# Eight experts of an FFN computed transposed, in 512-token steps and f32r passes, beside a test-time-training attention

## Chip, cores and metric

One Trainium2 chip, all 8 cores, one batch row of 1024 tokens on each; no core talks to another. The time is the device time of the slowest core in microseconds (us). The kernel before is run again beside every kernel that is compared with it.

## What is computed

Per row of x (1024 tokens, 128 channels): a layernorm, then x plus an attention part plus an FFN part.

```python
xn = layernorm(x)
# attention: 16 heads of 64, chunks of 64 tokens, a scan over chunks
q, k = silu(xn @ Wq.T), silu(xn @ Wk.T);  v = xn @ Wv.T
p_q = softmax(q @ W_in);   o = p_q @ W_out          # per chunk and head
p   = softmax(k @ W_in);   a = v @ W_out.T
g_z = -(p * a - p * sum(p * a))
W_in  = wi * W_in  - li * (k.T @ g_z);  W_out = wo * W_out - lo * (-p.T @ v)
attn = o @ Wo.T
# FFN: 8 experts, 128 -> 512 -> 128, gates from a softmax cut at top-p 0.8
h = relu(xn @ W1[e] + b1[e]);  y = h @ W2[e] + b2[e]
ffn = sum_e gate[:, e] * y_e
out = x + attn + ffn
```

## The kernel before

**Slots.** The scan has 16 chunks and 4 groups of heads (quads), which gives 64 units. The program of each engine is written out by hand as 66 slots (`for slot in range(SLOTS)`); slot s starts unit s and carries on the units s-1 and s-2. All engines run through their own list in order and meet at semaphores. TensorE's list for a slot is: map and z products of unit s (b_zm), the a products of unit s-1 and the gradients of unit s-2 (b_ag), in two slots of eight an `attend` (b_y; slots 6 and 8 of each eight), three transposes of unit s-1 (two for kv, one of pz), a part of the q/k or v projection of later tokens (slots 3 to 50: q and k in odd slots, v in even ones), and last the FFN's work. Unit s goes on from z: VectorE takes the maximum (nmax), ScalarE four exponentials (ez) with the copy p_tok of unit s-1 between the second and the third and the copy out_map behind the fourth, VectorE the reciprocal (erec), GpSimd the product pz. pz of unit s is transposed by TensorE in slot s+1.

**FFN work before.** Tokens go in steps of 256. `up(i)` makes two of the four 128-row parts of h, in three float32r passes each (high times high, high times the low rest of x, low weights times high x), six products of 256 columns into b_up; ScalarE's `relu` writes them to hbuf. `down(i)` makes 128 tokens of y with four plain f32 products (h as the stationary side) into b_exp; VectorE's `add_expert` multiplies by the gate, one number per partition, and adds to res. There are 64 ups. `ups_at(slot)` gives one up a slot from slot 3 on and two in slots 61 to 63; `down(i)` follows its up by two in the order of ups, and waits for h_ready. W1 is split into a high and a low part while it arrives (`split_hi` on ScalarE, `split_lo` on GpSimd, slots 1 to 8); W2 is loaded whole as f32.

**GpSimd's list for a slot**: decay of the states for unit s-1, pz of unit s, in slots 4 and 29 three steps of the gates, then split_lo. **VectorE's**: nmax of unit s, kv, pa_tok, states, g_tok, erec, silu of a q/k projection, and small steps of the layernorm and gates of the second half of the tokens in named places (LN_AT, RATE_AT, GATES_AT). **ScalarE's** ends with `relu`.

Operations made by the helpers `mm` and `mm3` all have line 608; they are told apart by their tiles.

Of the kernel before, what the change touches and what calls it, by code (L numbers as in the profile page):

```python
# [11 lines left out]
P = 128  # L12
# [7 lines left out]
def build(nc, x, wqT, wkT, wvT, w1, w2, b2, front_pack, row_pack, state_pack, woT, out):  # L20
# [17 lines left out]
    GC = GTOK // CHUNK  # L38
    PARTS = ((0, 2), (2, GT), (GT, TILES))
# [5 lines left out]
    with ctx:  # L45
# [13 lines left out]
        w1_s = [sb("w1_hi", [P, E, F], F32R), sb("w1_lo", [P, E, F], F32R)]  # L59
        w2_s = sb("w2_s", [P, E, FT, D])  # L60
# [46 lines left out]
        gate = sb("gate", [P, TILES, E])  # L107
# [23 lines left out]
        hbuf = sb("hbuf", [P, 2, FT, TOK])  # L131
# [19 lines left out]
        split_load = [sem(f"split_load{n}") for n in range(6 + E)]  # L151
# [41 lines left out]
        y_mm = sem("y_mm")  # L193
        y_used = sem("y_used")

# [34 lines left out]
        SPLIT += [(w1[e], [t[:, e] for t in w1_s]) for e in range(E)]  # L230
        QKV_SPLITS = 6
        VECTOR_SPLITS = 1
# [51 lines left out]
        GUESS_SLOT = 12
        POOL_GATES_SLOT, POOL_GATE_LINKS = (4, 29), (6, 7, 8)

        SIDE_READ_BY = [(rates_ready, 1), (rates_ready, 1), (tanh_lr_ready, 2), (rates_ready, 2)]
# [10 lines left out]
        def y_bank(i):  # L298

            return b_up if i == UPS - 1 else b_exp  # L300
# [23 lines left out]

        def ffn_of(i):

            return i // (2 * E), i // 2 % E, i % 2
# [13 lines left out]
        def _(eng):  # L341
# [32 lines left out]
            for n in range(LANDED + RING, len(SPLIT)):  # L374
                load_weights(n)
# [777 lines left out]
```

## Time and profile before

| | |
|---|---|
| median of 3 runs | 280.42 us (280.32 to 281.91) |
| profiled execution: time | 279.6 us |
| its span on the slowest core (core 5) | 277.7 us |
| spans of the 8 cores | 274.6 to 277.7 us |
| mean granted clock of TensorE | 0.988 to 1.000 |
| busy on the slowest core: TensorE, ScalarE, VectorE, GpSimd | 261.0, 198.8, 181.3, 100.6 us |

The span runs from the first to the last instruction; the execution's time is 1.9 us more. Times in the rows are in us from the span's start unless ns is written. PE is TensorE's products, PEld its weight loads, ACT ScalarE, DVE VectorE, POOL GpSimd, SPq the issuing of DMAs. A busy TensorE is modelled: products overlap in the pipeline, so the distance from one start to the next, which the chain of waits gives, is what a product costs, and not its own duration.

### The profile page before, as it was taken

The page shows a single profiled execution, that of the slowest core. Times are in us where ns is not written, and L with a number is a line of the kernel's source. Part 1 is how long each engine was busy: PE and PEld are TensorE (multiplying, and loading weights), DVE is VectorE, ACT ScalarE, POOL GpSimd, SP SyncE. Part 2 cuts the span into 40 slices and gives each one's busy share as a digit, 9 for nine tenths or more (in the row PEclk, how much of TensorE's full clock was granted, in tenths as well). Part 3 has the DMA queues.
Part 4 walks back from the last instruction along what each step waited for, and adds up shares of the span by engine and source line. Part 5 has one row for each costly group of instructions (what it writes and reads, how often), then busy time and mean ns, then how long its engine had stood idle before and what let it go on. Part 6 is the DMA issues. An engine that isn't in the chain of part 4 may idle for free.

```text
span 277.7 us, 11108 instructions; the slowest of 8 cores (274.6 to 277.7 us)
## 1 busy us (share of the span) xinstructions
PE 261.0 (94%) x4168; PEld 237.6 (86%) x4168; DVE 181.3 (65%) x786; ACT 198.8 (72%) x862; POOL 100.6 (36%) x152
## 2 busy tenths in 40 slices
PE   4759688999999999999999999999999999999996
PEld 3438587899999989999989989999999999999995
DVE  3714778758867868666678657677767677667422
ACT  2745888878877788667877767677767777777761
POOL 3432559554422323232254223223333234224210
PEclk9968999999999999999999999999999999999999
DMA  6998002200000000000000000000000000000000
GB/s 179 230 283 251 3 2 78 78 2 5 4 2 2 4 4 19 2 6 4 0 5 1 2 4 13 10 4 2 4 2 4 2 2 22 5 2 2 4 2 19
DMA packets 7876, 8.82 MB, mean 32 GB/s; under 512 B 2632, under 2 KB 4880, under 8 KB 7824
## 3 DMA queue, kind: packets, MB, share of 16 engines
q1 hardware_dynamic: 7600, 7.87, 10.5%
q8 instruction: 34, 0.56, 0.8%
q10 hardware_dynamic: 224, 0.24, 0.3%
q14 instruction: 18, 0.15, 0.2%
HBM read 7.59 MB, written 0.52 MB: 29 GB/s over the span
## 4 chain that ended last, share of the span: by engine, by line
PE 87%; ACT 3%; SPq 3%; DMA 3%; DVE 2%; issue 1%; DVEq 0%
PE b_exp L608 21%; PE b_up L608 15%; PE b_zm L608 14%; PE b_proj L608 11%; PE b_y L608 8%; PE b_ag L608 7%; PE b_ag L824 5%; DMA wo_s<-in_woT 3%; PE b_ag L828 2%; PE b_ag L825 2%; SPq L360 2%; ACT ez L530 2%; SPq L350 1%; DVE nmax L1037 0%; DVE qkT L989 0%
## 5 line engine op out<-in xcount | busy, mean ns | idle before, releaser
L530 ACT ACTIVATE ez<-b_zm,nmax 128x64 f32<-128x64 f32 x256 | 78.7, 319 | 50.6 <-DVE nmax L1037 50.5
L438 POOL TENSOR_TENSOR pz<-ez,erec 128x256 f32<-128x256 f32 x64 | 39.6, 618 | 125.7 <-DVE erec L1082 125.6
L608 PE MATMUL b_exp<-w_s,hbuf 128*128 128x128 f32 x504 | 66.9, 275 | 0.2 <-issue 0.2
L608 PEld LDWEIGHTS b_exp<-w_s,hbuf 128*128 128x128 f32 x504 | 61.6, 191 | 0.8 <-issue 0.6
L1037 DVE TENSOR_REDUCE nmax<-b_zm 128x4 f32<-128x256 f32 x64 | 27.1, 424 | 43.7 <-PE b_zm L608 43.5
L530 ACT ACTIVATION_READ_ACCUMULATOR ez<-b_zm,nmax 128x1 f32 x256 | 53.6, 209 | 0.0
L524 ACT ACTIVATE hbuf<-b_up,front_s 128x256 f32<-128x256 f32 x112 | 48.9, 513 | 0.7 <-PE b_up L608 0.7
L429 POOL TENSOR_TENSOR states<-states,rates 128x256 f32<-128x256 f32 x60 | 37.5, 625 | 27.2 <-PE b_ag L608 25.2
L1052 DVE TENSOR_TENSOR kv<-b_ag,rates 128x256 f32<-128x256 f32 x60 | 25.4, 424 | 17.9 <-PE b_ag L825 15.6
L608 PE MATMUL b_zm<-wo_s,states 64*64 64x128 f32 x512 | 29.0, 296 | 7.4 <-DMA wo_s<-in_woT 3.6
L608 PE MATMUL b_up<-xnT_hi,w_hi 128*128 128x256 f32 x112 | 32.5, 290 | 0.0
L608 PE MATMUL b_up<-xnT_hi,w_lo 128*128 128x256 f32 x112 | 31.5, 281 | 0.0
L608 PE MATMUL b_up<-xnT_lo,w_hi 128*128 128x256 f32 x112 | 31.3, 280 | 0.0
L1059 DVE CUSTOM_DVE_ANT_0 pa_tok<-b_ag,p_tok 128x64 f32<-128x64 f32 x120 | 22.1, 222 | 11.6 <-ACT p_tok L561 11.5
L1076 DVE SCALAR_TENSOR_TENSOR g_tok<-b_ag,s_tok,p_tok 128x64 f32<-128x64 f32 x120 | 28.2, 276 | 0.0
L608 PEld LDWEIGHTS b_zm<-wo_s,states 64*64 64x64 f32 x512 | 13.7, 132 | 15.4 <-issue 4.7
L608 PE MATMUL b_zm<-qkT,states 64*64 64x128 f32 x512 | 26.1, 271 | 0.0
L569 ACT ACTIVATE out_map<-b_zm 128x256 f32<-128x256 f32 x64 | 25.9, 405 | 0.0
L1071 DVE TENSOR_TENSOR states<-states,b_ag 128x256 f32<-128x256 f32 x60 | 25.0, 416 | 0.0
L561 ACT ACTIVATE p_tok<-b_ag 128x128 f32<-128x128 f32 x60 | 16.7, 278 | 10.9 <-PE b_ag L828 10.9
L1004 DVE SCALAR_TENSOR_TENSOR res<-b_exp,gate,res 128x128 f32<-128x128 f32 x63 | 21.6, 342 | 3.0 <-PE b_exp L608 2.9
L989 DVE SCALAR_TENSOR_TENSOR qkT<-tanh_s,b_proj 128x512 f32<-128x512 f32 x28 | 19.2, 685 | 4.7 <-ACT tanh_s L503 4.7
(152 smaller groups left out, 611.6 us busy)
## 6 DMA issues: line engine op xcount, KB each, us to landing
raw_ring<-in_w SPq DMA_DIRECT2D x6, 256.0 KB, 2.7
res<-in_x SPq DMA_DIRECT2D x2, 256.0 KB, 4.3
qkT<-in_wqT SPq DMA_DIRECT2D x2, 256.0 KB, 5.1
qkT<-in_wkT SPq DMA_DIRECT2D x2, 256.0 KB, 5.4
qkT<-in_wvT SPq DMA_DIRECT2D x2, 256.0 KB, 6.2
states<-in_state_pack SPq DMA_DIRECT2D x8, 64.0 KB, 5.0
wo_s<-in_woT SPq DMA_DIRECT2D x1, 512.0 KB, 7.2
qkT<-in_w SPq DMA_DIRECT2D x2, 256.0 KB, 8.3
```

What stands on the lines that cost most here:

```text
L429: eng.tensor_tensor(states[:, 0:2, bs], states[:, 0:2, bs], wd_s[:, :, bs, step * SC + c].unsqueeze(3).broadcast_to([P, 2, 2, CHUNK]), ALU ...
L438: eng.tensor_tensor(pz[:, r // QUADS % 2, r % QUADS], ez[:, r % 2], erec[:, r % 2].unsqueeze(2).broadcast_to([P, 4, CHUNK]), ALU.mult).the ...
L524: op = eng.activation(hbuf[:, e % 2, ft], up_bank(i)[:, n * TOK:(n + 1) * TOK], ACT.Relu, bias=b1_s[:, e * FT + ft:e * FT + ft + 1])
L530: return eng.activation(ez[:, r % 2, n], z_ps[:, n % 2, n // 2], ACT.Exp, bias=nmax[:, r % 2, n:n + 1], accum_out=esum[:, r % 2, n:n + 1])
L569: eng.activation(out_map[:, odd, 2 * k:2 * k + 2], map_ps, ACT.Copy).then_inc(map_ready, 1)
L608: return eng.matmul(o, a, b, start=start, stop=stop, **kw)
L1004: eng.scalar_tensor_tensor(res[:, tile], y_bank(i)[:, 0:D], gate[:, tile, e:e + 1], res[:, tile], ALU.mult, ALU.add).then_inc(y_used, 1)
L1037: eng.tensor_reduce(nmax[:, r % 2].rearrange("p (a b) -> p b a", b=2), z_ps, AX.X, ALU.max, negate=True)\
L1052: eng.tensor_tensor(kv[:, r % 2].rearrange("p a s d -> p (a s) d"), kv_ps.rearrange("p (a d) -> p a d", d=CHUNK), lr_s[:, k, :, step * SC ...
L1059: op = eng.tensor_tensor_reduce(out=pa_tok[:, h], in0=a_ps[:, h], in1=p_tok[:, r % 2, h], scale=1.0, scalar=0.0, op0=ALU.mult, op1=ALU.add ...
L1071: eng.tensor_tensor(blocks, blocks, grad_ps.rearrange("p h i d -> p i h d"), ALU.add).then_inc(state_ready, 1)
L1076: op = eng.scalar_tensor_tensor(g_tok[:, r % 2, h], a_ps[:, h], s_tok[:, r % 2, h:h + 1], p_tok[:, r % 2, h], ALU.subtract, ALU.mult)
```

## The change

- The FFN's steps are 512 tokens. `up(i)` makes one 128-row part of h for 512 tokens: three float32r products of 512 columns.
- `relu` runs twice on each bank, 512 columns each: once to h_full (f32), once to h_hi (float32r). GpSimd's new `lo_h(i)` subtracts them to h_lo.
- `down(i)` has W2's part as the stationary side and h as the moving one, three float32r products of 512 columns, so y comes out transposed (channels on partitions). Four downs add up one expert in b_exp.
- The gate is then a factor along columns: the transposed gates are stored to DRAM, and each expert's row is loaded back broadcast to 128 partitions (`load_gate_cols`, ring of 3). VectorE multiplies (`gate_expert`) and adds in SBUF (`sum_expert`); at the end of each half TensorE transposes the sum back (`transpose_ffn`) and VectorE adds it to res (`add_ffn`).
- W1 and W2 are both split, four experts held at a time: splits in slots 1 to 8, and eight more in slots 27, 28, 31, 32, 35, 36, 39 and 40.
- Ups start in slot 5. Slots 51 to 57 have two ups; all downs are done in slot 62. The second half's layernorm, rates and gates move some 8 to 14 slots earlier, GpSimd's three gate steps from slot 29 to 16.

```diff
+        FFN_SLOT = 5
+        EXTRA_SLOT = 51
+        EXTRAS = 7
         def ups_by(slot):
-            left = UPS - (UNITS - FFN_SLOT)
-            return min(max(slot - FFN_SLOT, 0) + max(left - EXTRA * max(UNITS - slot, 0), 0), UPS)
+            return min(max(slot - FFN_SLOT, 0) + min(max(slot - EXTRA_SLOT, 0), EXTRAS), UPS)
+        def downs_at(slot):
+            first_done = next(n for n in range(SLOTS) if ups_by(n) == UPS)
+            return [i - 2 for i in ups_at(slot) if i >= 2] + ([UPS - 2, UPS - 1] if slot == first_done else [])
+        def experts_at(slot):
+            return [i // FT for i in downs_at(slot) if i % FT == FT - 1]
+        def ffn_of(i):
+            block, g, e, ft = i // (GROUPS * HELD * FT), i // (HELD * FT) % GROUPS, i // FT % HELD, i % FT
+            return g, block * HELD + e, ft
...
+        T_SLOT, LOGITS_SLOT, ROUTE_SLOT = 9, 11, 12
+        POOL_GATES_SLOT, POOL_GATE_LINKS = (4, 16), (6, 7, 8)
+        FFN_ADD_SLOT = (58, UNITS)
# GpSimd
+            def lo_h(i):
+                eng.wait_ge(h_ready, i + 1)
+                if i >= 2:
+                    eng.wait_ge(down_mm, i - 1)
+                eng.tensor_tensor(h_s[1][:, i % 2], h_full[:, i % 2], h_s[0][:, i % 2].bitcast(F32), ALU.subtract)\
+                    .then_inc(h_lo_ready, 1)
                 if slot in POOL_GATES_SLOT:
                     for n in POOL_GATE_LINKS:
                         gates(POOL_GATES_SLOT.index(slot), n)
+                for i in ups_at(slot - 1):
+                    lo_h(i)
...
-                if 1 <= slot <= E:
-                    split_lo(QKV_SPLITS + slot - 1)
+                for n in splits_at(slot):
+                    split_lo(n)
# ScalarE
             def relu(i):
                 eng.wait_ge(up_mm, i + 1)
-                if i // 2 >= 2:
-                    eng.wait_ge(y_mm, 2 * (i // 2) - 2)
+                if i >= 2:
+                    eng.wait_ge(h_lo_ready, i - 1)
+                    eng.wait_ge(down_mm, i - 1)
+                for dst in (h_full[:, i % 2], h_s[0][:, i % 2]):
+                    op = eng.activation(dst, up_bank(i)[:], ACT.Relu, bias=b1_s[:, e * FT + ft:e * FT + ft + 1])
                 op.then_inc(h_ready, 1)
# TensorE
+                mm3(up_bank(i)[:], [w[:, e % HELD, ft * P:(ft + 1) * P] for w in w1_s], xnT_s,
+                    slice(g * GTOK, (g + 1) * GTOK)).then_inc(up_mm, 1)
             def down(i):
+                g, e, ft = ffn_of(i)
+                if ft == 0:
+                    if i == 0:
+                        eng.wait_ge(gateT_ready, 1)
+                    else:
+                        eng.wait_ge(y_used, i // FT)
...
+                eng.wait_ge(h_lo_ready, i + 1)
+                mm(b_exp[:], w_hi, h_hi, start=ft == 0, stop=False)
+                mm(b_exp[:], w_lo, h_hi, start=False, stop=False)
+                mm(b_exp[:], w_hi, h_lo, start=False, stop=ft == FT - 1).then_inc(down_mm, 1)
+            def transpose_ffn(g):
+                eng.wait_ge(ffnT_ready, FFN_SUMS[g])
+                if g == 0:
+                    eng.wait_ge(attn_added, TILES - 1)
+                for t in range(GT):
+                    op = eng.transpose(ffn_bank(g)[:, t * P:(t + 1) * P], ffnT[:, g, t * P:(t + 1) * P], id_s)
+                op.then_inc(ffn_mm, 1)
                 for i in ups[:1]:
                     up(i)
-                for i in ys[:1]:
+                for i in downs[:1]:
                     down(i)
                 for i in ups[1:]:
                     up(i)
-                    down(i - 2)
+                for i in downs[1:]:
+                    down(i)
+                if slot in FFN_ADD_SLOT:
+                    transpose_ffn(FFN_ADD_SLOT.index(slot))
# VectorE: gate_expert stands where add_expert stood (behind nmax), sum_expert at the slot's end
+            def gate_expert(q):
+                eng.wait_ge(down_mm, (q + 1) * FT)
+                eng.wait_ge(gate_cols_load[q % GATE_RING], 16 * (q // GATE_RING + 1))
...
+                eng.tensor_tensor(gated[:] if e else ffnT[:, g], b_exp[:], gate_cols[:, q % GATE_RING], ALU.mult)\
+                    .then_inc(y_used, 1)
+            def sum_expert(q):
+                eng.wait_ge(y_used, q + 1)
+                eng.tensor_tensor(ffnT[:, g], ffnT[:, g], gated[:], ALU.add).then_inc(ffnT_ready, 1)
+            def add_ffn(g, tiles_done):
+                eng.wait_ge(ffn_mm, g + 1)
+                eng.wait_ge(attn_added, tiles_done)
+                eng.tensor_tensor(res[:, g * GT:(g + 1) * GT], ffn_bank(g)[:].rearrange("p (t d) -> p t d", d=D),
+                                  res[:, g * GT:(g + 1) * GT], ALU.add).then_inc(ffn_added, 1)
...
+                for q in experts_at(slot - 1):
+                    gate_expert(q)
...
+                for q in experts_at(slot - 1):
+                    sum_expert(q)
```

## Rows read from the trace of the kernel before

**Rows 1.** Waits, longest first: who waited for whom, us in total, times, longest.
```profile
POOL pz L438 <- DVE erec L1082: 125.6, 62, 4.4
ACT ez L530 <- DVE nmax L1037: 50.5, 61, 4.1
```

**Rows 2.** Chain of waits: a q/k slot (164.19), a v slot (167.92), an attend: start, us, what.
```profile
164.19 0.60 PE b_zm L608 x16
...
167.92 0.60 PE b_zm L608 x16
168.52 0.35 PE b_ag L608 x24
168.86 0.26 PE b_ag L824
...
169.34 0.36 PE b_proj L608 x3
169.70 0.71 PE b_up L608 x6
170.41 0.89 PE b_exp L608 x8
171.30 0.60 PE b_zm L608 x16
...
175.98 1.02 PE b_y L608 x16
```

**Rows 3.** TensorE in order of time: slot 51 begins.
```profile
225.54 0.45 PE L608 MATMUL b_zm<-wo_s,states 64*64 64x128 f32 x8
```

**Rows 4.** ScalarE in the q/k slot of 164.19: start, us, instruction.
```profile
165.31 0.31 ACT L530 ACTIVATE ez<-b_zm,nmax 128x64 f32<-128x64 f32 x1 [1.37 <-DVE nmax L1037]
165.90 0.28 ACT L561 ACTIVATE p_tok<-b_ag 128x128 f32<-128x128 f32 x1
...
166.64 0.41 ACT L569 ACTIVATE out_map<-b_zm 128x256 f32<-128x256 f32 x1
166.90 0.63 ACT L503 ACTIVATE tanh_s<-b_proj 128x512 f32<-128x512 f32 x1
167.38 0.89 ACT L524 ACTIVATE hbuf<-b_up,front_s 128x256 f32<-128x256 f32 x2
```

**Rows 5.** VectorE, the same slot.
```profile
164.85 0.42 DVE L1037 TENSOR_REDUCE nmax<-b_zm 128x4 f32<-128x256 f32 x1 [1.97 <-PE b_zm L608]
...
167.23 0.17 DVE L1082 RECIPROCAL erec<-esum 128x4 f32<-128x4 f32 x1
167.57 0.69 DVE L989 SCALAR_TENSOR_TENSOR qkT<-tanh_s,b_proj 128x512 f32<-128x512 f32 x1 [0.17 <-ACT tanh_s L503]
```

**Rows 6.** GpSimd: pz in the same slot, and a subtraction of 512 columns.
```profile
167.47 0.61 POOL L438 TENSOR_TENSOR pz<-ez,erec 128x256 f32<-128x256 f32 x1 [1.84 <-DVE erec L1082]
...
47.40 1.28 POOL L401 TENSOR_TENSOR w_lo<-raw_ring,w_hi 128x512 fp32r<-128x512 f32 x1
```

**Rows 7.** VectorE, the same operation beside a busy GpSimd (47.75) and alone (151.57).
```profile
47.75 0.98 DVE L979 TENSOR_TENSOR gate<-keep,prob 128x32 f32<-128x32 f32 x1
...
151.57 0.18 DVE L979 TENSOR_TENSOR gate<-keep,prob 128x32 f32<-128x32 f32 x1
```

**Rows 8.** Idle stretches of TensorE at the start (in brackets): core 6, core 4.
```profile
10.67 0.69 PE L621 MATMUL b_y<-front_s,xn 128*128 128x128 f32 x2 [2.79 <-DVE xn L907]
...
12.58 0.69 PE L621 MATMUL b_y<-front_s,xn 128*128 128x128 f32 x2 [2.34 <-DVE xn L907]
```

**Rows 9.** Stretches of 2 us, core 6, core 4; the granted clock is the last but two.
```profile
12.00:14.00 2.00, 1.71 (x8) 1.71 (x9) 0.66 (x2) 0.84 (x3) 0.00 (x0) 0.50 1.02 293
...
14.00:16.00 2.00, 1.80 (x8) 1.80 (x9) 0.57 (x2) 0.84 (x3) 0.00 (x0) 1.00 0.92 302
```

**Rows 10.** The end: the last add (VectorE), and the issue of the last two output stores.
```profile
275.33 0.35 DVE L1004 SCALAR_TENSOR_TENSOR res<-b_up,gate,res 128x128 f32<-128x128 f32 x1 [0.54 <-PE b_up L608]
...
274.82 1.23 SPq L382 DMA_DIRECT2D out<-res  x2
```

More of the change, by code:

```diff
@@ L150, in build @@
         row_load = sem("row_load")
-        split_load = [sem(f"split_load{n}") for n in range(6 + E)]
+        split_load = [sem(f"split_load{n}") for n in range(6 + 2 * E)]
         w_in_load = sem("w_in_load")
@@ L296, in up_bank, with ffn_bank, sums_before, gateT_bank @@
             return b_proj if i > FULL - FFN_SLOT and (i - FULL + FFN_SLOT) % 2 else b_up
-        def y_bank(i):
-            return b_up if i == UPS - 1 else b_exp
+        def ffn_bank(g):
+            return b_exp if g else b_y
+        def sums_before(q):
+            return sum(expert_of(n)[1] > 0 for n in range(q))
+        FFN_SUMS = [sums_before(1 + max(q for q in range(GROUPS * E) if expert_of(q)[0] == g)) for g in range(GROUPS)]
+        def gateT_bank(g):
+            return b_y if g else b_exp
         def unit_of(r):
@@ L601, in _ @@
                     relu(i)
-                if 1 <= slot <= E:
-                    split_hi(QKV_SPLITS + slot - 1)
+                for n in splits_at(slot):
+                    split_hi(n)
         @block.tensor
@@ L651, in transpose_gates @@
                 eng.wait_ge(gate_chain, (g + 1) * GATE_LINKS)
-                eng.wait_ge(y_used, len([i for n in range(GATE_T_SLOT[g]) for i in ys_at(n)]))
+                if g:
+                    eng.wait_ge(rates_ready, 2)
+                else:
+                    eng.wait_ge(first_vT_ready, QUADS)
                 for t in range(GT):
-                    op = eng.transpose(b_exp[0:E, t * P:(t + 1) * P], gate[:, g * GT + t], id_s)
+                    op = eng.transpose(gateT_bank(g)[0:E, t * P:(t + 1) * P], gate[:, t], id_s)
                 op.then_inc(gateT_mm, 1)
@@ L857, in _ @@
                         spread_rates(g)
-                ups, ys = ups_at(slot), ys_at(slot)
+                ups, downs = ups_at(slot), downs_at(slot)
                 for i in ups[:1]:
                     up(i)
-                for i in ys[:1]:
+                for i in downs[:1]:
                     down(i)
@@ L864, in _ @@
                     up(i)
-                    down(i - 2)
-                if not ups:
-                    for i in ys[1:]:
-                        down(i)
+                for i in downs[1:]:
+                    down(i)
+                if slot in FFN_ADD_SLOT:
+                    transpose_ffn(FFN_ADD_SLOT.index(slot))
         @block.vector
@@ L1041, in _ @@
                 small_work(slot, 0)
-                for i in ys_at(slot - 1)[-1:]:
-                    add_expert(i)
+                for q in experts_at(slot - 1):
+                    gate_expert(q)
                 if learns(r := slot - 1):
```

189 lines of the change are left out of this document (107 added, 82 removed).

## The prediction, made before the changed kernel was run

> **What bounds the kernel now.** I read the shares of busy time, then the waits, then the chain of waits, then each engine in order of time inside single slots. TensorE is busy 94% of the span. In the waits [rows 1] the long sums belong to GpSimd and ScalarE, which wait for work; from 42 us on the chain of waits runs through TensorE alone. So a slot costs what TensorE's list costs. The chain gives it item by item [rows 2]: map and z 0.60, a and gradients 0.35, three transposes 0.48 (168.86 to 169.34), a v projection 0.36, up 0.71, down 0.89. That is 3.38 us for a v slot (167.92 to 171.30) and 3.73 for a q/k slot (164.19 to 167.92), and an attend adds 1.02 or 1.24. Slot 51, the first without a projection, begins at 225.54 [rows 3]; from there to the span's end are 52.2 us.
>
> But unit s has a serial chain beside this, which the new kernel will need. Offsets from the slot's start at 164.19 [rows 4 to 6]: nmax at 0.66, first exponential at 1.12, p_tok at 1.71, erec at 3.04, pz from 3.28 to 3.89. Today nobody waits for pz before the next slot's transpose, at 1.3 us of that slot.
>
> **Part 1: TensorE's products, a gain.** No float32r product of 512 columns is in the trace. Six of 256 columns take 0.71 us [rows 2], 0.118 each, of which 256 columns at the granted 2.4 GHz are 0.107. With the same fixed 0.011 a product of 512 takes 0.225 (bounds: 0.213, columns alone, and 0.236, twice 0.118). Up: 3 x 0.225 = 0.675 against 0.71. Down: 0.675 against 0.89. That is 0.25 us a slot, and 10.5 us over slots 9 to 50, as long as nothing else ends last (7.6 to 13.6 with the bounds). In slots 3 to 8 ScalarE, VectorE and GpSimd still end last; two slots lose their relu and the layernorm comes in: I put nothing there, plus or minus 2.
>
> **Part 2: ScalarE.** Two relus of 256 take 0.89 [rows 4]. At 512 columns I add the step from out_map (256 columns, 0.41) to tanh (512, 0.63) to each: the pair takes 1.33 and the next instruction follows 1.19 after its start (bounds: 0 and 0.2 more). relu now also waits for the down of its own slot, which is TensorE's last item. So it starts when the next slot starts, ends 1.25 into it, and the first exponential moves from 1.12 to 1.25. out_map is then done at about 2.98. The next z waits for it, at 3.13 in a v slot and 3.48 in a q/k slot. ScalarE keeps up, by 0.15 us; the eight new splits (0.5 on ScalarE) break this about twice: +1.
>
> **Part 3: GpSimd, single ups.** lo_h is a subtraction of 512 columns like the split's, 1.28 us [rows 6]. Up of slot s-2, relu at its end, lo_h in GpSimd's slot s-1 behind pz, down in slot s. From pz's end at 4.0 it ends at 5.3 of its slot, which is 1.8 to 2.2 of the next, and down is due there at 2.4 to 2.8. Hidden, with 0.6 to spare. In slot 16 three gate steps (2.3 us) stand ahead of lo_h, behind the sum of slot 15: +2.7 once.
>
> **Part 4: VectorE.** 64 adds of 0.34 go; 16 gate_expert and 14 sum_expert of 512 columns (0.69, as silu [rows 5]) come. gate_expert reads b_exp and fits in behind nmax. sum_expert has both operands in SBUF. The same small product took 0.18 alone and 0.98 beside a GpSimd instruction of 1.28 that had started at 47.40: it ended with it [rows 6, 7]. Eight sums (slots 15 to 47, every fourth but 27) fall in q/k slots behind silu, at 4.1 of the slot, just after lo_h has started at 4.0. They wait until 5.3 and end at 5.9, 2.4 us into the next slot, where nmax is due at 0.66. The exponentials start 1.6 late, and z of the slot after waits for out_map: 1.5 us where that slot has no attend (3 times), 0.3 where it has one (5 times), +6. If the sum comes first, this is 0. The moved small steps of layernorm and gates meet a busier GpSimd: +1.5.
>
> The Trainium skill, "SBUF — State Buffer", section "Who interferes with whom", has this as an exclusive lock that a VectorE operation with two SBUF operands and a GpSimd operation take in turn, each for its whole length. By that rule the whole remaining length is waited for, as in the rows; without it the sum would be 6 us lower.
>
> **Part 5: the double slots, the largest term.** In slots 51 to 57 two ups and two downs stand in a slot. The two that are brought down, a and b, had their ups in the slot just before, and GpSimd makes their lo_h in this slot, behind pz of this slot: the distance of two slots has become one. So TensorE issues z, does its items and up(i) until 2.1, and then waits for the whole chain: relu of b to 1.25, p_tok 1.84, erec 3.17 (p_tok plus 1.33, as now), pz 3.41 to 4.02, lo_h(a) to 5.26, down(a) to 5.97, up to 6.65; lo_h(b) ends at 6.49, so down(b) runs to 7.32, and the next z stands behind it. A double slot lasts 7.3 us, where TensorE has work for 4.1. Today's relus need no GpSimd, and such a slot (61 to 63) is not longer than its work. This follows from the order of the lists and from durations of rows; nothing covers it.
>
> From slot 51 on: slot 51, where only b is late, 6.5 (with a sum that takes GpSimd's turn, 0.5); 52 to 57: 6 x 7.32, attends in 54 and 56 that push p_tok by 0.64 and 0.86, three sums of 0.5 ahead of pz: 46.9; slot 58, one down behind its lo_h and four transposes: 6.4; 59 and 60, which ScalarE's chain bounds: 6.0; 61 with a lo_h at its end 3.6; 62, whose last down waits for its lo_h behind pz: 5.4. In slot 63 nothing of the FFN is left to cover the last unit: z, maximum, exponentials, erec to 2.6, a sum, pz to 4.0, attend to 5.2, transposes back, two adds to 6.5, then four stores that all waited for the last add. Two store issues take 1.23 [rows 10], so four 2.5 where one stood behind the last add at 275.33; with the 2.0 us from there to the span's end today the tail is 10.3. Together 85.1 against 52.2: +33.
>
> DMAs: W2's 2 MB go out of the start, whose chain ends with wo_s, issued ahead of it: 0. The columns of the gates, 256 KB each, are asked for three experts (12 slots) ahead: 0.
>
> **Sum** against the profiled execution's own 279.6 (span 277.7 and 1.9): -10.5 + 1 + 2.7 + 6 + 1.5 + 33 = +33.7, so 313. The median of the runs is 0.8 above that execution, inside what a measurement of this kernel can tell from no change, 1%.
>
> **Rivals.**
> *The clock falls in the double slots: slower still.* TensorE idles 3.2 us in each (2.1 to 5.3). At the start core 6 idled 2.79 and was then granted 0.50, the lower level, 1.2 GHz; core 4 idled 2.34 and kept 1.00, 2.4 GHz [rows 8, 9]. Seven such stretches lie beyond the first. Against it: there the work before was sparse too, and here 4 us of dense work stand between them. TensorE's items on the chain (z and what stands before p_tok's transpose, down, up, down: 3.4 us) double in a slot that is hit. Two of seven hit: +7, 320; all: +22, 335. The skill's "TensorE: Matmul & The Clock Gate", section "What's actually happening", says that the throttled state is the default and that activity releases it; by that the dips come and go, and 320 is nearer than 335. Chance 0.25 for 318 and above.
> *The sums don't collide.* silu's end and lo_h's start are 0.1 us apart; if the sum wins the turn, or VectorE's reading of b_exp moves things, 6 us and perhaps the 2.7 are gone: 305. Chance 0.15 for 298 to 308.
> *Faster: TensorE's saving holds and the double slots are cheap.* The point is whether lo_h is done when the double slot's downs are due (2.1 us). If GpSimd and the chain ran so that a slot cost its 4.1 us of work, slots 51 to 58 would be 25 us shorter; without the collisions too, 279.6 + 33.7 - 25 - 10 = 278, and with a tail that overlaps 272. Against it: down(a) waits for a count that only the instruction behind pz can raise. Chance 0.04.
> *Part of it:* z to pz shorter than I chain it, 288 to 298. Chance 0.04.
> *It doesn't do what it says:* if the wider products cost no less, the 10.5 are gone as well, 323; that is inside the first rival's span.
>
> **Chances.** Forecast, 308 to 318: 0.5. The range of 8 in 10 takes that, the collisions' rival down to 303 and the clock's up to 328. Faster by over 1%: 0.04; within 1%: 0.02; slower by over 1%: 0.94.
>
> **What the profile would show.** The chain of waits of a single slot: b_up x3 and b_exp x3 of about 0.67 each. TensorE full until slot 50, save in the slots behind the sums. sum_expert's rows of 1.3 to 1.9 us up to slot 47. From slot 51 on TensorE at 5 to 6 tenths busy, waiting for GpSimd's h_lo, starts of b_zm 7.3 us apart. At the end one VectorE add of 512 columns and four stores. I am wrong if TensorE stays full through slots 52 to 57, or if ScalarE ends last from slot 9 on: then each slot is longer and the 10.5 shrink.

## The result, and the profile after

The changed kernel takes 331.07 us (median of 4 runs, 329.77 to 332.25); the kernel before, run beside it, took 281.17 (280.32 to 282.78). The ratio is 1.177 (1.167 to 1.186): slower, as forecast, but by 50 us where 34 were predicted, and above the range's upper end of 328.

The profiled execution took 331.0 us with a span of 329.2 on its slowest core, 6. The starts of b_zm on TensorE cut it into stages like those the sum was made of:

| stage | before | predicted | after |
|---|---|---|---|
| up to slot 1 | 24.9 | 24.9 | 26.7 |
| slots 1 to 8 | 35.3 | 35.3 (±2) | 36.9 |
| slots 9 to 50 | 165.4 | 166.1 | 165.4 |
| slots 51 to 57 (two ups each in the new kernel) | 23.9 | 53.4 | 63.9 |
| slots 58 to 62 | 18.4 | 21.4 | 25.1 |
| slot 63 to the span's end | 9.9 | 10.3 | 11.3 |
| outside the span | 1.9 | 1.9 | 1.8 |
| execution | 279.6 | 313.2 | 331.0 |

From slot 51 on it is 100.3 us, where 85.1 were predicted and the kernel before took 52.2: a miss of 15.1. The page shows where to look before any instruction is read: lines are busy time, TensorE's busy share in 40 slices, its granted clock in the same slices, and one group.

```profile
PE 268.7 (82%) x3664; PEld 210.8 (64%) x3664; DVE 188.7 (57%) x754; ACT 230.1 (70%) x870; POOL 192.0 (58%) x224
PE   5477777999988899999998999999676657777844
...
PEclk9679979999999999999999999999956898775987
...
L481 POOL TENSOR_TENSOR h_lo<-h_full,h_hi 128x512 fp32r<-128x512 f32 x64 | 81.9, 1284 | 0.0
```

A slice is 8.2 us. From the 29th on (230 us, slot 51) TensorE's busy share is 5 to 7 tenths, and from the 30th on its clock is down too, to 5 to 9 tenths. GpSimd, 100.6 us busy before, now has 192.0. The waits say who holds TensorE up; before, it was the others that waited [rows 1]:

```profile
PE b_exp L696 <- POOL h_lo L481: 28.3, 11, 3.6
```

**A single slot** (chain of waits, slot 21 from 114.70; start, us, what), to be laid beside [rows 2]:

```profile
114.70 0.67 PE b_zm L696 x16
...
116.90 0.69 PE b_up L696 x3
117.59 0.70 PE b_exp L696 x3
118.30 0.60 PE b_zm L696 x16
```

Up and down are 0.69 and 0.70 against 0.71 and 0.89 before, 0.233 for a product of 512 columns, near the upper bound of 0.236. A q/k slot is now 3.51 (3.73 before), a v slot 3.22 (3.38), so the gain is 0.22 and 0.16 and not 0.25: 8 us over 42 slots.

**A double slot**, 53, all engines in order of time (start, duration, engine, line, operation; in brackets the idle time before it and what ended it):

```profile
245.04 0.70 PE L696 MATMUL b_zm<-wo_s,states 64*64 64x128 f32 x8
...
246.25 0.42 DVE L1142 TENSOR_REDUCE nmax<-b_zm 128x4 f32<-128x256 f32 x1 [7.30 <-PE b_zm L696]
...
247.33 0.28 ACT L649 ACTIVATE p_tok<-b_ag 128x128 f32<-128x128 f32 x1
...
247.60 0.40 PE L696 MATMUL b_up<-xnT_hi,w_lo 128*128 128x512 f32 x1
...
248.66 0.17 DVE L1187 RECIPROCAL erec<-esum 128x4 f32<-128x4 f32 x1
...
248.74 0.66 DVE L1107 TENSOR_TENSOR ffnT<-ffnT,gated 128x512 f32<-128x512 f32 x1
...
248.90 0.97 POOL L518 TENSOR_TENSOR pz<-ez,erec 128x256 f32<-128x256 f32 x1 [1.77 <-DVE erec L1187]
...
249.84 2.49 POOL L481 TENSOR_TENSOR h_lo<-h_full,h_hi 128x512 fp32r<-128x512 f32 x2
...
251.24 0.76 PE L696 MATMUL b_exp<-h_hi,w_hi 128*128 128x512 f32 x1 [3.24 <-POOL h_lo L481]
...
253.93 0.63 PE L696 MATMUL b_exp<-h_hi,w_hi 128*128 128x512 f32 x1
...
255.34 0.49 PE L696 MATMUL b_zm<-wo_s,states 64*64 64x128 f32 x4
```

This is the forecast chain, link by link: z, nmax, exponentials and p_tok, erec, pz, lo_h, then the first down, the up and the second down, and only then the next z. TensorE waits 3.24 us for h_lo. But the slot is 10.30 us long and not 7.3. Its z takes until 1.2 us, twice as long as in a single slot; its products at the end last 0.63 where 0.40 is usual, and stand 0.43 apart where 0.23 is usual. The granted clock (last but two), in stretches of 2 us, says why:

```profile
237.00:239.00 2.00, 0.71 (x4) 0.23 (x2) 1.54 (x9) 1.60 (x10) 0.04 (x1) 1.00 0.00 0
239.00:241.00 2.00, 0.09 (x1) 0.09 (x1) 0.00 (x0) 0.00 (x0) 1.98 (x3) 0.72 0.00 0
241.00:243.00 2.00, 2.00 (x5) 1.61 (x6) 0.00 (x0) 0.33 (x1) 1.08 (x1) 0.50 0.00 0
...
247.00:249.00 2.00, 1.00 (x6) 0.52 (x4) 2.00 (x11) 1.47 (x10) 0.23 (x2) 1.00 0.20 69
249.00:251.00 2.00, 0.00 (x0) 0.00 (x0) 0.40 (x1) 0.00 (x0) 2.00 (x2) 0.78 0.18 62
251.00:253.00 2.00, 1.76 (x4) 1.49 (x5) 0.00 (x0) 0.03 (x1) 1.33 (x2) 0.50 0.00 0
```

About the time TensorE waits for h_lo the clock falls from 2.4 to 1.2 GHz, so the downs, the up and the next z run at half speed. It is back at 2.4 GHz in the next slot's list and falls again at its wait. On this core it fell so in slots 52, 53 and 55 to 58; slot 54 kept it through its wait but began at the low level. Slots 52 to 57 lasted 9.52, 10.30, 9.05, 9.63, 9.88 and 8.88 us: all six were hit. Over all eight cores they lasted 8.0 to 10.5 us.

**The sum beside lo_h** (VectorE and GpSimd, the end of slot 35 and the start of slot 36):

```profile
171.55 1.28 POOL L481 TENSOR_TENSOR h_lo<-h_full,h_hi 128x512 fp32r<-128x512 f32 x1
...
171.68 1.70 DVE L1107 TENSOR_TENSOR ffnT<-ffnT,gated 128x512 f32<-128x512 f32 x1
...
173.30 0.41 DVE L1142 TENSOR_REDUCE nmax<-b_zm 128x4 f32<-128x256 f32 x1
```

0.66 us of work takes 1.70 and nmax stands behind it. Five sums take 1.70 (in slots 24, 32, 36, 40 and 44), those in slots 16 and 48 take 0.68. Slots 36 and 44 are 4.49 and 4.48 us, a single v slot without a sum 3.22. Slot 20 is as long, 4.63 us, but GpSimd has little part in that. Its sum takes 0.89 us and is late, since ScalarE had 0.97 us of work on the rates (109.48 to 110.45) ahead of the tanh that silu, and the sum behind it, wait for:

```profile
111.57 0.89 DVE L1107 TENSOR_TENSOR ffnT<-ffnT,gated 128x512 f32<-128x512 f32 x1
```

**Slots 16 and 17** (5.83 and 5.37 us). In slot 16 VectorE is late: comparisons of the gates, which the change moved here, meet lo_h and the decay. The first takes 1.54 us (0.42 in the version with lo_h first in every slot, below), and nmax starts 3.5 us into the slot. GpSimd's three gate steps stand behind pz of slot 16 and so fall into TensorE's slot 17 (from 97.17); the lo_h behind them ends 3.5 us after pz. One row of VectorE, two of GpSimd:

```profile
92.03 1.54 DVE L1066 TENSOR_TENSOR gt<-prob 128x256 f32<-128x256 f32 x1
...
98.03 0.73 POOL L489 TENSOR_TENSOR eq<-eq,front_s 128x256 f32<-128x256 f32 x1
...
100.34 1.26 POOL L481 TENSOR_TENSOR h_lo<-h_full,h_hi 128x512 fp32r<-128x512 f32 x1
```

**Slot 3**, where nmax comes 1.56 us after z's start (36.70) and not 0.74:

```profile
36.65 0.84 DVE L980 BATCH_NORM_STATS2 stats<-res 128x6 f32<-128x128 f32 x4
...
37.01 1.28 POOL L473 TENSOR_TENSOR w_lo<-qkT,w_hi 128x512 fp32r<-128x512 f32 x1 [0.43 <-ACT w_hi L547]
...
37.41 0.93 DVE L1062 TENSOR_TENSOR prob<-gexp,grec 128x32 f32<-128x32 f32 x1
...
38.26 0.41 DVE L1142 TENSOR_REDUCE nmax<-b_zm 128x4 f32<-128x256 f32 x1
```

**The end**: the attend of unit 63 (twice the usual length, at the low clock), the one wide add, the four stores, to be laid beside [rows 10]:

```profile
321.64 1.98 PE L696 MATMUL b_y<-out_map,pz 128*64 128x128 f32 x16 [3.13 <-POOL pz L518]
...
325.12 0.69 DVE L1112 TENSOR_TENSOR res<-b_exp,res 128x512 f32<-128x512 f32 x1 [0.74 <-PE b_exp L827]
...
325.84 1.76 SPq L454 DMA_DIRECT2D out<-res  x4
```

### The profile page after: what moved, and what is told of

It reads as the page before. It is cut to its first block, busy times and chain, and to the rows that moved or that the text cites. A ratio compares the mean times of both kernels' runs of the same rounds, so it can differ in the third digit from the quotient of the medians.

```text
span 329.2 us, 10144 instructions; the slowest of 8 cores (322.2 to 329.2 us)
## 1 busy us (share of the span) xinstructions
PE 268.7 (82%) x3664; PEld 210.8 (64%) x3664; DVE 188.7 (57%) x754; ACT 230.1 (70%) x870; POOL 192.0 (58%) x224
## 4 chain that ended last, share of the span: by engine, by line
issue 29%; PE 28%; ACT 16%; POOL 14%; DVE 6%; DMA 3%; SPq 3%; POOLq 0%; ACTq 0%; DVEq 0%
ACT ez L618 8%; POOL h_lo L481 8%; PE b_up L696 5%; PE b_exp L696 5%; PE b_zm L696 4%; PE b_y L696 4%; PE b_proj L696 4%; DMA wo_s<-in_woT 3%; POOL states L509 3%; POOL pz L518 2%; PE b_ag L696 2%; ACT h_hi L613 2%; DVE qkT L1088 2%; ACT out_map L657 2%; SPq L408 2%
## 5 line engine op out<-in xcount | busy, mean ns | idle before, releaser
L518 POOL TENSOR_TENSOR pz<-ez,erec 128x256 f32<-128x256 f32 x64 | 41.4, 647 | 81.1 <-DVE erec L1187 76.3
L481 POOL TENSOR_TENSOR h_lo<-h_full,h_hi 128x512 fp32r<-128x512 f32 x64 | 81.9, 1284 | 0.0
L613 ACT ACTIVATE h_full<-b_up,front_s 128x512 f32<-128x512 f32 x55 | 38.5, 700 | 38.8 <-PE b_exp L696 33.8
L618 ACT ACTIVATION_READ_ACCUMULATOR ez<-b_zm,nmax 128x1 f32 x256 | 56.0, 219 | 0.0
L696 PE MATMUL b_exp<-h_hi,w_hi 128*128 128x512 f32 x64 | 28.8, 451 | 28.9 <-POOL h_lo L481 28.3
L613 ACT ACTIVATE h_hi<-b_up,front_s 128x512 fp32r<-128x512 f32 x55 | 38.2, 695 | 0.0
L696 PEld LDWEIGHTS b_exp<-h_hi,w_hi 128*128 128x128 f32 x64 | 13.1, 204 | 37.2 <-POOL h_lo L481 21.7
L696 PE MATMUL b_exp<-h_lo,w_hi 128*128 128x512 f32 x64 | 27.6, 431 | 0.0
L696 PE MATMUL b_exp<-h_hi,w_lo 128*128 128x512 f32 x64 | 27.2, 425 | 0.0
L696 PE MATMUL b_up<-xnT_hi,w_hi 128*128 128x512 f32 x55 | 23.0, 418 | 0.0
```

The source lines that it names most:

```text
L481: eng.tensor_tensor(h_s[1][:, i % 2], h_full[:, i % 2], h_s[0][:, i % 2].bitcast(F32), ALU.subtract)\
L518: eng.tensor_tensor(pz[:, r // QUADS % 2, r % QUADS], ez[:, r % 2], erec[:, r % 2].unsqueeze(2).broadcast_to([P, 4, CHUNK]), ALU.mult).the ...
L613: op = eng.activation(dst, up_bank(i)[:], ACT.Relu, bias=b1_s[:, e * FT + ft:e * FT + ft + 1])
L618: return eng.activation(ez[:, r % 2, n], z_ps[:, n % 2, n // 2], ACT.Exp, bias=nmax[:, r % 2, n:n + 1], accum_out=esum[:, r % 2, n:n + 1])
L696: return eng.matmul(o, a, b, start=start, stop=stop, **kw)
```

## The experiments

All are edits of the changed kernel, and all times are compared with runs of the kernel before on the same chip. The changed kernel itself stood at a ratio of 1.177.

### The clock: warm TensorE while it waits

Twelve small products whose result nobody reads are put into the wait of slots 52 to 58. GpSimd's chain is as it was.

```diff
+                if 52 <= slot <= 58:
+                    eng.wait_ge(h_ready, ups[0])
+                    for _ in range(12):
+                        mm(up_bank(ups[0] + 1)[:, 0:P], id_s, id_s)
                 for i in downs[:1]:
                     down(i)
```

> The changed kernel with 12 products of 128x128 in f32 added on TensorE in each of slots 52 to 58, ahead of the down that waits for h_lo, into the bank that the next up overwrites; nothing that the output needs is changed. By the rows of before one takes 0.22 us, so 2.7 of the 3.2 us of idling are filled and nothing is done sooner. My theory (the waits are as predicted, 7.3 us a slot, and the other 2 us of a slot come from the lower clock that the idling brings): slots 52 to 57 go from 57.3 us to 45 to 49, slot 58 from 8.2 to about 6.4, the granted clock stays 1.00 there, the kernel takes 313 to 319 us. Rival (the slots are long because the chain through ScalarE, VectorE and GpSimd is longer than I chained it, and the clock only goes along): no change, 329 to 333, or longer by what the added products push back.

Measured: 322.4 us (318.9 to 323.1), ratio 1.146 (1.135 to 1.156). TensorE does more work and the kernel is 9 us faster. From slot 51 to the end it took 90.0 us and not 100.3. Slots 52 to 57 took 49.6 (8.38, 8.10, 8.32, 8.10, 8.54, 8.11) and not 57.3, and slot 58 took 6.7 and not 8.2. Stretches of 6 us, the warmed kernel:

```profile
246.00:252.00 6.00, 5.03 (x52) 4.53 (x43) 3.07 (x12) 2.31 (x12) 3.88 (x4) 1.00 0.16 46
252.00:258.00 6.00, 6.00 (x84) 5.08 (x83) 2.03 (x10) 4.27 (x14) 1.32 (x3) 1.00 0.02 4
```

and the changed kernel:

```profile
246.00:252.00 6.00, 2.76 (x36) 2.10 (x29) 3.16 (x12) 2.27 (x11) 3.72 (x4) 0.78 0.14 46
252.00:258.00 6.00, 6.00 (x65) 4.55 (x63) 0.42 (x1) 3.23 (x8) 0.95 (x2) 0.59 0.00 0
```

So the clock is 10 of the 15 us missing from slot 51 on, and that is a lower bound: slot 52 still has a low stretch on this core and takes 8.38 us, where it takes 7.69 on cores 4, 6 and 7, which had none. The expectation was missed on the long side, 49.6 us for 45 to 49, 6.7 for 6.4 and 322 for 313 to 319. At full clock a double slot is 7.7 to 8.5 us, 0.3 to 0.4 more than the terms of the prediction give (7.3 to 8.2), and slot 63 has its attend at the low level (1.98 us) behind a wait that was not warmed.

**With five products in place of twelve**, so that a wait of some 2 us is left:

> The changed kernel with 5 of the 12 added products of 128x128 in each of slots 52 to 58: 1.1 us of work, which leaves TensorE an idle stretch of 2.1 to 2.3 us a slot. With 12 the slots took 8.1 us at a clock of 1.00, with none 9.5. Theory from the rows of before (an idle stretch of 2.34 us was followed by no fall, one of 2.79 by one): the clock stays at 1.00 in most of the slots, 8.0 to 8.3 us each, 319 to 324 us. Rival (any idle stretch in such a slot is enough): slots of 9 us and more, 328 to 332.

Measured: 325.0 us (two runs), ratio 1.159 (1.149 to 1.169), and neither reading alone: slots 52 to 57 took 7.87, 9.49, 8.42, 9.53, 8.52, 8.11. The wait that remains alternates (0.73, 2.54, 1.68, 2.54, 1.68, 2.53 us). The first of the 2.54s in TensorE's order of time, then the stretches around it:

```profile
250.22 0.47 PE L696 MATMUL b_exp<-h_hi,w_hi 128*128 128x512 f32 x1 [2.54 <-POOL h_lo L481]
```

```profile
248.00:250.00 2.00, 0.00 (x0) 0.00 (x0) 0.38 (x1) 0.00 (x0) 2.00 (x2) 1.00 0.14 49
250.00:252.00 2.00, 1.78 (x5) 1.46 (x6) 0.00 (x0) 0.51 (x1) 1.31 (x2) 0.69 0.00 0
252.00:254.00 2.00, 2.00 (x9) 1.13 (x11) 0.00 (x0) 0.75 (x2) 0.00 (x0) 0.50 0.00 0
```

The clock fell within 2 us of the end of that wait and made its slot 9.49 us. The last one, of 2.53 us in slot 57, kept it and had 8.11 us. Over the eight cores 13 of the 24 waits of 2.5 us in slots 53, 55 and 57 had a fall and a slot of 9.0 to 9.7 us; the other eleven slots took 8.1. None of the 16 waits of 1.7 us in slots 54 and 56 had one. A wait of 2.5 us may cost the clock or not.

### The order of GpSimd's list in the double slots

lo_h stands ahead of decay and pz from slot 51 on. Nothing else is touched.

```diff
             for slot in range(SLOTS):
+                for i in ups_at(slot - 1) if slot >= 51 else ():
+                    lo_h(i)
...
-                for i in ups_at(slot - 1):
+                for i in ups_at(slot - 1) if slot < 51 else ():
                     lo_h(i)
```

> The changed kernel with one thing moved: from slot 51 on GpSimd does lo_h first in its slot, ahead of the states' decay and of pz. My theory (the double slots wait for lo_h because it stands behind pz of the same slot): lo_h(b) then ends at 2.6 us of the slot, pz still at 4.0, both downs find their h_lo, the slot falls to TensorE's work, 4.2 to 4.4 us and 1.1 more with an attend; slots 51 to 58 take 34 to 38 us where they take 72.0; TensorE no longer idles 3 us, so the clock stays at 1.00; the kernel takes 293 to 299 us. Rival (relu of b, which waits for the down of its own slot, is what the downs wait for, or the late pz now holds the next slot): 305 to 325.

Measured: 290.8 us (289.8 to 291.4), ratio 1.036 (1.030 to 1.042): 40 of the 50 us, and 2 us below the 293 to 299 expected. Slots 51 to 58 took 35.4 us where they had taken 72.0, within the expectation. In order of time, slot 53 of this kernel:

```profile
239.06 0.45 PE L698 MATMUL b_zm<-wo_s,states 64*64 64x128 f32 x8
...
239.20 2.69 POOL L481 TENSOR_TENSOR h_lo<-h_full,h_hi 128x512 fp32r<-128x512 f32 x2 [0.23 <-PE b_exp L698]
...
241.09 0.39 PE L698 MATMUL b_exp<-h_hi,w_hi 128*128 128x512 f32 x1
...
242.57 0.97 POOL L520 TENSOR_TENSOR pz<-ez,erec 128x256 f32<-128x256 f32 x1
...
243.29 0.45 PE L698 MATMUL b_zm<-wo_s,states 64*64 64x128 f32 x8
```

Both lo_h are done at 2.8 us of the slot, the downs run at 2.0 and 3.4, pz still makes the next slot's transpose, and the slot is 4.23 us, which is TensorE's work. On this core the clock stays at 1.00 from slot 51 until the wait ahead of the last attend. GpSimd's order in the double slots decides 40 us; this holds the waits and the clock that falls with them, of which the warmed kernel gave back 10.

**lo_h first in every slot:**

```diff
+                for i in ups_at(slot - 1):
+                    lo_h(i)
                 if learns(r := slot - 1):
...
-                for i in ups_at(slot - 1):
-                    lo_h(i)
```

> lo_h first in GpSimd's slot in all slots. My theory: the gain of the late slots as in the kernel where only these are moved, and besides lo_h is over (at 2.5 us of the slot) when the sum comes at 4.1, and it no longer stands behind the gate steps of slot 16; slots 20, 36 and 44 go from 4.5 to 3.3 to 3.6 us, slots 16 and 17 from 5.8 and 5.4 to 4.7 and 3.6 to 4.5; 287 to 293 us, 5 to 8 less than with the late slots alone. Rival (decay and pz come later behind lo_h and hold TensorE's transpose or the states): single slots get longer by 0.1 to 0.5 us and the whole is slower than with the late slots alone.

Measured: 289.8 us (286.8 to 292.1), ratio 1.029 (1.020 to 1.038), which cannot be told from the version above. Slots 16 and 17 fell to 4.42 and 3.51 (5.83 and 5.38), as the theory had it. Slots 36 and 44 fell to 3.76 and 3.64 (theory 3.3 to 3.6), but slot 20 stayed at 4.45, and slots 18, 29, 34, 37 and 42 rose by 0.7 to 0.9 each. TensorE in slot 29, whose pz stands behind a w_lo and an lo_h:

```profile
141.86 0.33 PE L927 MATMUL b_ag<-front_s,pz 128*128 128x128 f32 x1 [0.63 <-POOL pz L520]
```

So the rival's mechanism is there too, and the gain of 5 to 8 us was not. From slot 9 to slot 51 the median of the cores is 165.1 us against 165.6. (From slot 1 on the slowest cores have 204.2 and 203.3, but they differ in slots 5 and 6, 11.4 and 10.4 us together, where most cores of both have 9.7.)

### VectorE's sum

The sum stands ahead of erec, 3 us into the slot, and not at its end.

```diff
+                for q in experts_at(slot - 1):
+                    sum_expert(q)
                 if live(r := slot):
                     eng.wait_ge(exp_ready, r + 1)
                     eng.reciprocal(erec[:, r % 2], esum[:, r % 2]).then_inc(erec_ready, 1)
```

> The changed kernel with one thing moved: sum_expert stands ahead of the reciprocal erec in VectorE's slot, where GpSimd is idle, and not at the slot's end behind silu, where lo_h has just started. My theory (the sum waits for lo_h's whole rest because both read SBUF through one shared way, and this makes the slot behind it long): the sum's rows go from 1.7 to about 0.66 us, slots 20, 36 and 44 from 4.5 to 3.3 to 3.7 us, the rest of the single slots stays; pz comes 0.6 us later in eight slots, hidden. 326 to 329 us, 2 to 5 less. Rival (the slot behind a sum is long because of ScalarE's relus and not because of the sum): those slots stay at 4.5 and the time at 330 to 332.

Measured: 332.3 us (330.3 to 335.0), ratio 1.185 (1.176 to 1.194): none of the 2 to 5 us expected shows in the time. The local effect is there. The sum of slot 35 and the nmax behind it:

```profile
172.13 0.68 DVE L1107 TENSOR_TENSOR ffnT<-ffnT,gated 128x512 f32<-128x512 f32 x1
...
173.39 0.42 DVE L1142 TENSOR_REDUCE nmax<-b_zm 128x4 f32<-128x256 f32 x1
```

0.68 us and not 1.70, and slots 20, 36 and 44 took 3.85, 3.76 and 3.25 (4.63, 4.49, 4.48). But slots 24, 32, 40 and 48 grew by 0.1 to 0.5 and 33 and 41 by 0.2, since erec and pz now come behind the sum. From slot 1 to 51 it took 200.4 us against 202.3, and from slot 9 on, in the median of the cores, 163.4 against 165.5: some 2 of the 6 us the prediction set aside for the sums.

**Behind the next slot's work**, with lo_h first in the double slots:

```diff
-                for q in experts_at(slot - 1):
+                for q in (experts_at(slot - 1) if slot >= 60 else experts_at(slot - 2)):
                     sum_expert(q)
```

> The kernel with lo_h first from slot 51 on (290.8 us), and sum_expert moved by one slot, to the end of the next slot, which has no silu. My theory of the sums (a sum behind silu meets lo_h and waits; when it stood ahead of the reciprocal the slots 20, 36 and 44 fell by 0.8, 0.7 and 1.2, but the later reciprocal took that back elsewhere): here the sum comes at 3.2 us of the slot, ahead of pz, for 0.66 us, and delays pz by 0.5, hidden. Slots 20, 36 and 44 go from 4.5 to 3.3, slots 24, 32, 40 and 48 from 4.6 to 4.5, nothing gets longer by over 0.1: 4 us less than with lo_h first alone, 285 to 288. Rival (any place costs what it gains): 290 to 292.

Measured: 290.7 us (288.9 to 292.1), ratio 1.036 (1.030 to 1.043), not told from the version without it, so the 285 to 288 expected were missed. Slots 20, 36 and 44 fell as before, to 3.84, 3.75 and 3.24, and slots 24, 32, 40 and 48 were 4.4 to 4.5, but slot 18 rose from 4.01 to 5.53 and slot 17 from 5.39 to 5.93. What made these two longer is not shown.

### Three repairs together

lo_h first in the double slots and the sum a slot later, with the gate steps of slot 16 behind lo_h and the FFN's transposes and its add in slot 63, ahead of the last attend.

```diff
+                for i in ups_at(slot - 1) if slot < 51 else ():
+                    lo_h(i)
                 if slot in POOL_GATES_SLOT:
...
-        FFN_ADD_SLOT = (58, UNITS)
+        FFN_ADD_SLOT = (58, UNITS - 1)
```

> As with the sum one slot later, and two things more: in slot 16 GpSimd does its three gate steps behind lo_h; and the second half's transposes and add of the FFN stand in slot 63, ahead of the last attend, so that only tile 7 waits for that. My theory: slots 16 and 17 together from 11.2 to 8.5 to 9.5 us; from the start of slot 63 to the end 8.3 to 9.3 us where it is 11.3 now. 280 to 284, level with the kernel before (280) within what can be told. Rival for the end (the last unit's chain, the attend and one store bound it, the FFN's add was beside it): under 1 us from there, 283 to 286.

Measured: 284.1 us (284.0 to 285.2), ratio 1.014 (1.008 to 1.021), at the upper end of what was expected and still slower than the kernel before, by 0.8 to 2.1%. Slots 16 and 17 took 9.1 us, as expected (11.2), but slot 18 rose to 5.2, so the three together took 14.3 us (15.2 in the changed kernel). Slot 63 to the end took 9.1 (11.3). Against the kernel before, this one is 1.7 us better from slot 1 to 51 (199.0 and 200.7), 0.9 worse before slot 1, and 5.2 worse from slot 51 on (57.4 and 52.2). Slots 51 to 57 hold two ups and two downs and take 32.1 us for it where one up and one down took 23.9, and slots 58 to 62 give back only 2.2 of that.

### The low part of h left out

GpSimd's lo_h, the second relu and the third product of each down are left out, so the output lacks the product of W2 with the low part of h.

```diff
-                for dst in (h_full[:, i % 2], h_s[0][:, i % 2]):
+                for dst in (h_s[0][:, i % 2],):
...
-                eng.wait_ge(h_lo_ready, i + 1)
+                eng.wait_ge(h_ready, i + 1)
                 mm(b_exp[:], w_hi, h_hi, start=ft == 0, stop=False)
-                mm(b_exp[:], w_lo, h_hi, start=False, stop=False)
-                mm(b_exp[:], w_hi, h_lo, start=False, stop=ft == FT - 1).then_inc(down_mm, 1)
+                mm(b_exp[:], w_lo, h_hi, start=False, stop=ft == FT - 1).then_inc(down_mm, 1)
```

> The changed kernel without the low part of h: no lo_h on GpSimd, one relu, and down with two products (the term of low h times high W2 is left out, so the output is less precise). All the rest as changed. My theory (what the split of h costs is lo_h's place, the lock with the sums and the clock that falls behind them, far more than its 64 products of 0.23 us, 15 us): single slots 3.28 and 2.98 us, slots 20, 36, 44 about 3.1, slot 16 and 17 together 8.3, double slots 3.8 and the clock 1.00 there; 268 to 275 us, 56 to 63 less than the changed kernel. Rival (the double slots are long because of relu's wait for the down of its own slot and the chain to the next z): 290 or more.

Measured: 270.8 us (268.3 to 271.6), ratio 0.964 (0.957 to 0.972). The only version faster than before, 60 us under the changed kernel. A double slot is 3.75 us, so without lo_h the other lists, here with one relu and one product fewer, do not make it 10. Slots 16 and 17 are 4.79 and 3.28, single slots 3.29 and 3.09. One part of the expectation was missed: slots 20, 36 and 44 took 4.69, 3.70 and 3.70 and not 3.1. Their sums take 0.68 us here, so this much of their length is the sum's place ahead of nmax (and in slot 20 the late silu), and not the wait for lo_h.

### The layernorm of the second half

Its first four steps go from slots 2 to 4 to slots 4 and 5, and the guess on GpSimd from slot 4 to 5.

```diff
-        LN_AT = {(2, 3): 0, (3, 1): 1, (3, 2): 2, (4, 1): 3, ...}
+        LN_AT = {(4, 3): 0, (5, 1): 1, (5, 2): 2, (5, 3): 3, ...}
-        GUESS_SLOT = 4
+        GUESS_SLOT = 5
```

> The changed kernel with the first four steps of the second half's layernorm put back from slots 2 to 4 to slots 4 and 5 (and GpSimd's rstd guess to slot 5). Nothing else is moved. Theory: slots 3 and 4 (3.88 and 4.13 us against 3.55 and 3.37 before the change) are long because stats (four instructions, 0.74 us) stands ahead of prob and pushes it under GpSimd's w_lo, where it waits for it (0.93 us against 0.19), so that nmax comes 1.56 us after z's start and not 0.74. Then slots 3 and 4 fall to about 3.6 and 3.4, slot 5 may give 0.3 back, and from slot 1 to slot 9 it takes 36.0 us where the changed kernel took 36.9 and the kernel before 35.3. The time as a whole, 330.5, cannot be told from the changed kernel's. Rival: these slots are long for the splits and the missing ups, and the steps cost the same wherever they stand: 36.8 to 37.0.

Measured: 330.1 us (329.5 to 332.1), ratio 1.176 (1.166 to 1.186), not told from the changed kernel's, as expected. Slot 3 took 3.08 us (3.88) and slot 4 3.80 (4.13), on all eight cores: prob found GpSimd idle. Slots 5 and 6 have to be taken together, since a stretch of low clock falls into one or the other: the changed kernel has 4.34 and 5.30 on its slowest core and 3.06 and 6.59 on core 2. They took 10.1 us (9.6). From slot 1 to slot 9 it was 36.2 us, between the theory's 36.0 and the 36.9 of the changed kernel; three of the cores had 36.8 to 37.5. Both in order of time, first slot 3, then what slot 5 now holds:

```profile
37.95 0.19 DVE L1062 TENSOR_TENSOR prob<-gexp,grec 128x32 f32<-128x32 f32 x1
...
38.19 1.27 POOL L473 TENSOR_TENSOR w_lo<-qkT,w_hi 128x512 fp32r<-128x512 f32 x1 [0.44 <-ACT w_hi L547]
...
47.93 1.27 POOL L473 TENSOR_TENSOR w_lo<-raw_ring,w_hi 128x512 fp32r<-128x512 f32 x1
...
47.99 1.22 DVE L983 TENSOR_TENSOR mean<-stats 128x4 f32<-128x4 f32 x1
```

An addition of four elements on a partition, 0.16 us when alone, took 1.22: the wait moved from prob to mean.

**The same steps moved in the version with three repairs:**

> The version with lo_h first in the double slots, the sum one slot later, the gate steps behind lo_h and the transposes in slot 63, with the same layernorm steps moved as well. Theory: 1 us under that version, 283 us (282 to 285), and still not faster than the kernel before. Rival: 284 to 286, the steps cost the same elsewhere.

Measured: 285.0 us (283.5 to 285.9), ratio 1.015 (1.008 to 1.023). The time shows no gain over the version it was made from, but the rival does not follow: from slot 1 to 51 the median of the cores is 198.2 us against 199.0, about what the steps gave above. On the slowest core slot 1 begins at 28.1 us, where it began at 25.7 in that version, which is enough to hide it.

## Why the prediction missed, step by step

**Part 5, the double slots, is where it failed, and by the clock.** The chain was right: z to pz, pz to lo_h, down(a), up, down(b), the next z. The version with lo_h first shows that GpSimd's order is the cause: its slots 51 to 58 are 36.6 us shorter. The step that failed is the clock put under the sum: every duration in the 7.3 us was one at 2.4 GHz, and the fall of the clock was kept out as a rival of 0.25. Measured, every double slot from 52 on runs a part of its items at 1.2 GHz. From slot 51 on the miss is 15.1 us; the warmed kernel gives at least 10.2 of them to the clock (from slot 51 to the end 90.0 against 100.3).

**The other 4.9 us** are what the warmed kernel still has above the 85.1 of the prediction. Slots 52 to 57 are 2.7 of them, 0.7 of this the low stretch that slot 52 still has there. In slot 53 of that kernel its last three items take 0.77, 0.70 and 0.79 us from start to start, where I had 0.67 for each: 0.2 of the 0.3 a slot. Slot 63 to the end is 1.5: its list runs at the low clock (the attend takes 1.98 us, and I had 1.2), and its last add ends 8.4 us in where I had 6.5; the four store issues gave 0.75 back (1.75 us and not 2.5). The rest is in slots 51 and 58 to 62.

**The rival "the clock falls"** had the mechanism right, but both its count and its price were off. The count: all were hit, not two of seven. My argument against it was that 4 us of dense work stand between the waits. In the rows of 2 us above, that work brings the clock back to 1.00 and does not keep it there through the next wait. Core 4's stretch of 2.34 us at full clock [rows 8, 9] was a weak bound: waits of 2.5 to 2.8 us went either way. The price: I doubled all 3.4 us of TensorE's items, and measured it is 0.7 to 2.2 us a slot over the warmed one, as the low level does not last through all of them. Its "all seven" case gave 335, and that 331 is near it is luck: 3.4 us at the start and 4.9 at the end came from elsewhere. The Trainium skill's "TensorE: Matmul & The Clock Gate", section "What's actually happening", calls the throttled state the default one that activity releases. The trace agrees (back at 1.00 in 247 to 249, at 0.50 again in 251 to 253). I drew from it that the dips would be few, and they came and went in nearly every slot.

**Part 1, the wider products, right in kind, 8 us and not 10.5.** 0.233 us a product and not 0.225, inside its bounds (7.6 to 13.6).

**Parts 2 to 4, right as a sum, and in part by luck.** Slots 9 to 50 took 165.4 us, predicted 166.1. Slots 16 and 17 cost 3.3 us over their like, and I had 2.7 in slot 16 for GpSimd's gate steps. These made slot 17 long by 1.9; the other 1.4, in slot 16, are VectorE's own gate steps beside lo_h, and the sum. The sums cost 4.6: 1.3 in slots 36 and 44, near the predicted 1.5, 0.2 in slots 24, 32 and 40, and 1.4 in slot 20, which mostly has another reason, the late silu; predicted 6. Five of the eight sums waited as forecast. In slots 36 and 44 too the lock is only a part: without lo_h they are still 0.6 over a slot of that kernel without a sum. For the 1 us of the splits and the 1.5 of the small steps nothing is left over in the stage's sum: slots 9, 11 and 12, into which steps moved, grew by 2.5 us, and slots 19, 25 and 26, out of which steps moved, fell by 3.5.

By "SBUF — State Buffer" of the Trainium skill, section "Who interferes with whom", the SBUF port that VectorE and GpSimd share is locked for a whole instruction; the trace agrees in the rows shown, 1.70 for 0.66, 0.93 for 0.19, 1.22 for 0.16, ending 0.55, 0.05 and 0.01 us after GpSimd's instruction. But the 6 us were not to be had by moving the sum: two other places gave back some 2 us each between slots 9 and 51.

**Slots 1 to 8 were put at 0, plus or minus 2, and cost 1.6; the start was put at 0 and cost 1.8.** Of the 1.6 slots 3 and 4 are 1.1. There it was the layernorm that comes in, as named there, and by the lock of Part 4 once more: stats pushes prob under w_lo. Moving its steps took these 1.1 out and put 0.5 into slots 5 and 6. Those two are the other 0.5 us, and what makes them longer is not shown. The 1.8 are the start of slot 1 on the slowest core. Over the eight cores the mean of that start went from 23.4 to 24.0 only. It lies between 23.2 and 25.4 in the ten versions above, none of which changes anything ahead of slot 1, and in most of these executions it scatters over 3 to 6 us between the cores; nothing was run to tell it apart.

**Rivals that fell**: "the sums don't collide" (they do), "faster" and "part of it" (the double slots are as expensive as chained, and more).

## What to carry to other kernels

When a step is given an operation on another engine, look at where it stands in that engine's list where the distance between producer and consumer is shortest, not where it is usual: here the order of GpSimd's list in the slots from 51 on made 40 of 50 us. When a stage is read from one core, look whether the others agree: a low stretch of the clock, or the start, moved 1 us and more between cores of one execution. When a forecast makes TensorE wait for some 3 us again and again, put its own items on the chain at 1.2 GHz, and weigh the other case as the rival. A VectorE operation with two operands in SBUF costs what is left of GpSimd's instruction beside its own time, however small it is (1.22 us for one of 0.16); moving it only helps if the new place has GpSimd idle and nothing urgent behind it.

## What the runs showed of the hardware that was not expected

- TensorE's list may end sooner with more work in it: 12 idle products in each of seven slots took 9 us off the kernel, and the stretches of low clock in slots 53 to 57 were gone.
- The level of the clock changes more than once in a slot of 9 to 10 us. In the double slots waits of TensorE of 0.97 us or less never cost it, nor did the 16 of 1.7 us. Longer ones went either way, on cores that run the same list. Over the eight cores there was a fall behind the wait of 1.8 us in slot 51 on 4 of 8 in the changed kernel and on 5 and 6 of 8 in the kernels with twelve and five added products, behind 13 of 24 waits of 2.5 us, behind 15 of 21 of 2.8 us, and behind all but one of 31 waits of 3.2 to 3.7 us (the one: 3.54 us, core 1, slot 57, a slot of 8.43 us). What decides there stays open.
- A float32r product of 512 columns costs 0.233 us within a group at full clock and 0.43 at the low level (from start to start; from start to end a single one shows 0.40 and 0.63).
